# Two row sums moved one quad on, the last maxima unit in front of the last scores, and a copy in front of an exponential

## The chip, the cores and the metric

The kernel runs on the 8 cores of one Trainium2 chip. All cores run the same program on different tokens and exchange nothing. The metric is the device time of one execution in microseconds (us), taken on the slowest core.

## The reference

Two batches of 1024 tokens of width 128 go through one "sandwich" layer: multi-query attention with 16 heads (one shared 64-wide head that is both key and value, with a learned null key in front), its output projected, layer-normed and added to the input; then a mixture-of-experts feed-forward (8 experts of 352 hidden units, top 2, and a shared expert), also layer-normed and added.

```python
q  = (ln(x) @ Wq) per head * 64**-0.5 ;  kv = [null_kv ; ln(x) @ Wkv]
attn = softmax(causal(q @ kv.T))
x  = x + ln((attn @ kv) @ Wout)
h  = ln(x) ; comb = top-2 of softmax(h @ gate_w.T)
y  = sum_e comb[:, e] * swiglu(h, w1[e], w2[e], w3[e]) + swiglu(h, sw1, sw2, sw3)
x  = x + ln(y)
```

## The kernel before

Each core owns 256 query tokens (every fourth token of its batch) and all 1024 keys. The 16 heads are worked off in four **quads** of four heads (q = 0 to 3). The program is written out engine by engine: TensorE (PE), VectorE (DVE), ScalarE (ACT), GpSimd (POOL) and SyncE (SP, which issues the DMAs) each run their own instruction list in order, and wait for each other on semaphores.

Within a quad the attention is cut into **steps**, each up to 1024 columns of scores: quad 0 has steps 0 to 5, quad 1 steps 6 to 10, quad 2 steps 11 to 15, quad 3 steps 16 to 21. For a step, PE makes the scores (`score`, L814; high part L839, low part L843, mask L869 and the edge rows L873 to L875), ACT takes exponentials (L664 into `psums` for the first key tile, L671 into `probs` for the others), PE multiplies them with the values (`weigh`, L883, matmul L897) into the bank `o_ps`, and POOL adds the exponentials up (L421) for the denominators.

While quad q is worked on, PE also makes the **maxima units** of quad q+1: 14 matmuls of 130 to 512 columns (L796), numbered 0 to 13, each followed by a maximum on DVE (L1204 for the masked ones, with a read of the accumulator behind it, L1208 for the others). They go through the three rotating banks of `misc`; a unit takes a bank when the DVE work of the use three places back is done (`take`, L759). After unit 13, DVE folds the parts into `m_all` (L1215), PE turns it (L804, "mt"), and DVE spreads it over rows of `q_hi` (L1229), which the low parts of the next quad's scores read. In the same rotation stand the queries of quad q+2 (L781, "q") and the denominators of quad q-1 (L810, "den"), which DVE then inverts and multiplies into the heads (`normalize`, L1233 to L1253).

Where units stand is a table by position in the quad, `FILL` (L170), for quads 1 and 2. PE's loop (L1031) issues, at position p of quads 1 and 2, first the scores of step p+1, then the first two entries of `FILL[p]` (three where p = 2), then the weighings of `WEIGH_AT[p]`, then the rest of `FILL[p]`. At the last position it issues the high parts of the next quad's first scores, then `FILL[4]` (mt, den), then the low parts, then the weighings. DVE takes the same table in the same order.

Three more places matter. At the turn from one quad to the next, PE may not weigh the new quad's first step before ACT has copied `o_ps` of the old quad into `o_sb` (`take_heads`, L603, called at L679 to L681, behind that first step's exponential), since `o_ps` is one bank. DVE sums the rows of the output weights (`w_sum`, L1330) and of the core's own tokens (`x_sum`, L1332) in front of unit 0 made during quad 1; both are used only after all maxima (L1370, L1371, and `x_mean` on ACT, L697). And in quad 1 ACT copies `sel` (L687) between the steps.

Of the kernel before, what the change touches and what calls it, by code (L numbers as in the profile page):

```python
# [61 lines left out]
def sandwich_layer(nc, x_own, x_keys, wq, wide_f, wide_b, wout, w_up, sw2, w2, select, out):  # L62
# [55 lines left out]
    def total(parts):  # L118
        return sum(QH * (t1 - t0) for _, t0, t1 in parts)

    def others(s):

        return [part for part in steps[s][1] if part[0]]
# [6 lines left out]
    def edge_groups(s):  # L130

        q = steps[s][0]
        if s == start[q + 1] - 1:
            return (KB // 2, KB) if q == QUADS - 1 else (0, KB)
        return (0, KB // 2) if s == LQ + BLOCK_STEPS - 1 else None
# [31 lines left out]

    WARM = (16, 3, 3, 8)
    WARM_LOADED, WARM_UNITS = (0, 4, 8), (4, 7, 8)
    FILL = {0: ["max"] * 5, 1: ["max"] * 3 + ["q"], 2: ["max"] * 5, 3: ["max"], 4: ["mt", "den"]}  # L170
    UNITS_AHEAD = 3

    def fill_of(q):
        if q == QUADS - 1:
            return {0: [("den", q - 1, 0)]}
        made, count = {}, 0
        for pos, kinds in (FILL if q else FIRST_FILL).items():
            made[pos] = []
            for kind in kinds:
                if kind == "den":  # L180
                    if q > 0:
                        made[pos].append(("den", q - 1, 0))
                elif kind == "q":
                    if q + 2 < QUADS:
                        made[pos].append(("q", q + 2, 0))
                else:
                    made[pos].append((kind, q + 1, count if kind == "max" else 1))
                    count += kind == "max"
        assert count == U
        return made  # L190
# [21 lines left out]
    with ExitStack() as ctx:  # L212
        def sb(name, shape, dt=F32):
            return ctx.enter_context(nc.sbuf_tensor(name, shape, dt))

        def sem(name):
            return ctx.enter_context(nc.semaphore(name))
# [33 lines left out]
        o_sb = sb("o_sb", [P, 2, HALF])  # L251
# [41 lines left out]
        o_ps = ctx.enter_context(nc.psum_tensor("o_ps", [P, CH], F32))  # L293
# [25 lines left out]
        av_done, o_copied, summed, sums_ready = sem("av_done"), sem("o_copied"), sem("summed"), sem("sums_ready")  # L319
# [26 lines left out]
        def step_cols(s):  # L346
            return scores[:, s % 2, :, :].rearrange("p b n -> p (b n)")
# [203 lines left out]
        def _(act):  # L551
# [22 lines left out]
            def high_queries(q):  # L574

                bank = pairs_of(query_bank(q))
                act.wait_ge(q_filled, q + 1)
                if q == 0:
                    act.wait_ge(rows_cleared, 1)
                for odd in range(2 if q else 1):  # L580
                    act.activation(queries_of(rounded_queries(q), q, odd)[0:DH], bank[odd * DH:(odd + 1) * DH], ACT.Copy
                                   ).then_inc(q_high, 1)

            def high_experts(c):
                act.wait_ge(up_loaded[c], 16)
                act.activation(wu_hi[:, :, chunk(c)], wu_raw[:, c % NRAW, :, :], ACT.Copy).then_inc(up_high, 1)  # L586

            def high_down(n):

                if n == 0:  # L590
                    act.wait_ge(down_loaded, DOWN_LOADS)

                    act.wait_ge(q_filled, QUADS)
                i0, i1 = DOWN_CUT[n]
                rows = PIECES[i0][1]
                act.activation(down_hi[0:rows, i0:i1, :], down_w[0:rows, i0:i1, :], ACT.Copy).then_inc(down_high, 1)

            def take_heads(q, src, dst):

                if q >= 2:  # L600

                    act.wait_ge(o_done, q - 1)
                act.activation(dst, src, ACT.Copy).then_inc(o_copied, 1)  # L603
# [50 lines left out]

            for s, (q, parts) in enumerate(steps):
                pos, first = place[s], 0
                act.wait_ge(scores_ready, s + 1)
                if parts[0][0] == 0:
                    _, t0, t1 = parts[0]
                    if q >= 2 and t0 == 0:  # L660

                        act.wait_ge(den_filled, q - 1)
                    first = QH * (t1 - t0)
                    done = act.activation(psums[:, q % 2, QH * t0:QH * t1], step_cols(s)[:, 0:first], ACT.Exp)  # L664
                if others(s):
                    if step_no[s] >= NPB:

                        old = slot_step[step_no[s] - NPB]
                        act.wait_ge(av_done, old + 1)
                        act.wait_ge(summed, sums_after[old])  # L670
                    done = act.activation(probs[:, step_no[s] % NPB, 0:total(parts) - first],  # L671
                                          step_cols(s)[:, first:total(parts)], ACT.Exp)
                done.then_inc(probs_ready, 1)
                if edge_groups(s):
                    e0, e1 = (QH * g for g in edge_groups(s))
                    act.activation(probs_edge[:, q % 2, e0:e1],
                                   step_cols(s)[0:KB, total(parts):total(parts) + e1 - e0], ACT.Exp
                                   ).then_inc(edge_ready, 1)
                if pos == 0 and q:  # L679
                    act.wait_ge(av_done, s)  # L680
                    take_heads(q - 1, o_ps[:], o_sb[:, (q - 1) % 2, :])  # L681
                for kind, of, _ in fill_of(q).get(pos - 1, []):
                    if kind == "q":
                        high_queries(of)
                if s == SEL_AT:
                    act.wait_ge(sel_loaded, 16)
                    act.activation(sel[:].rearrange("e g n -> e (g n)"), sel_raw, ACT.Copy).then_inc(sel_ready, 1)  # L687
                for c in HIGH_AT.get(s, ()):
                    high_experts(c)
                for n in DOWN_AT.get(s, ()):  # L690
                    high_down(n)
                if s == BLOCK_STEPS - 1:
                    high_queries(1)
# [476 lines left out]
        def _(dve):  # L1170
            links = [0]

            def link(ins):

                links[0] += 1
                ins.then_inc(vec, 1)
                dve.wait_ge(vec, links[0])
# [10 lines left out]
            def low_queries(q):  # L1188
                bank = pairs_of(query_bank(q))
                for odd in range(2):  # L1190
                    part = queries_of(q_split, q, odd)
                    dve.wait_ge(q_high, 2 * q + odd + 1)
                    dve.tensor_tensor(part[DH:P], bank[odd * DH:(odd + 1) * DH], part[0:DH].bitcast(F32),  # L1193
                                      ALU.subtract).then_inc(q_low, 1)
# [15 lines left out]
            def whole_maxima(q, groups=slice(0, KB), n=U):  # L1210
                dve.wait_ge(unit_max, U * q + n)
                if q or groups.start:

                    dve.wait_ge(mt_filled, q + 1 if q else 1)
                dve.tensor_reduce(m_all[:, groups], m_part[:, groups, :], AX_X, ALU.max).then_inc(m_ready, 1)  # L1215
# [108 lines left out]
            spread_rows(0, 1)  # L1324
            low_queries(1)
            for q in range(QUADS - 1):
                if q == 1:

                    dve.wait_ge(wout_loaded, 16)
                    link(dve.tensor_reduce(w_sum[:], wout_sb[:], AX_X, ALU.add))  # L1330
                    dve.wait_ge(own_loaded, 16)
                    dve.tensor_reduce(x_sum[:], x_sb[:], AX_X, ALU.add).then_inc(x_summed, 1)  # L1332
                    dve.wait_ge(x_summed, 1)
                work = [use for pos, made in sorted(fill_of(q).items()) for use in made]
                for use in [use for use in work if use[0] == ("den" if q else "q")]:

                    work.remove(use)
                    work.append(use)
                for kind, of, i in work:
                    if kind == "q":  # L1340
                        low_queries(of)
                    elif kind == "max":
                        maxima(of, i)
                        if i == U - 1:
                            whole_maxima(of)
                    elif kind == "mt":
                        for half in range(2):
                            spread_rows(of, half)
                    elif kind == "den":
                        normalize_quad(of)  # L1350
# [171 lines left out]
```

## Time and profile before

Three runs: 125.36, 125.67 and 126.33 us; the median is 125.67 us.

| | us |
|---|---|
| median of the runs | 125.67 |
| the profiled execution's own time | 125.27 |
| its span on the slowest core (core 7) | 123.5 |
| spans of the eight cores | 122.4 to 123.5 |
| PE busy | 115.1 (93% of the span) |
| DVE busy | 91.7 (74%) |
| POOL busy | 79.7 (65%) |
| ACT busy | 77.4 (63%) |

The granted TensorE clock is 0.991 to 0.996 of full speed on all cores. The span is what lies between the first and the last instruction; the profiled execution took 125.27 us, 1.8 us more than its span. Times inside the trace count from the span's start. The stretches: up to about 34 us loading, normalisation, keys, values and quad 0; from 34 to 50.4 us the end of quad 0 and most of quad 1; to 65.3 us quad 2; to about 83 us quad 3; then the projection, the norms and the experts.

### The profile page before, as it was taken

How to read it: one execution, taken by the hardware profiler on the slowest of the kernel's cores; microseconds unless marked ns; L12 is line 12 of the kernel's file. 1: busy time of each engine (PE TensorE's matmuls, PEld its weight loads, DVE VectorE, ACT ScalarE, POOL GpSimd, SP SyncE). 2: the span in 40 equal slices, each digit the busy share in tenths (PEclk: the TensorE clock that was granted, in tenths of full speed). 3: DMA queues.
4: the chain of work that ended last, by engine and by line, in shares of the span. 5: the costliest groups of instructions: out<-in, count | busy, mean ns of one | idle time of the engine just before them, and what ended most of it. 6: DMA issues, size and time to landing. Idle time of an engine off the chain costs nothing.

```text
span 123.5 us, 2357 instructions; the slowest of 8 cores (122.4 to 123.5 us)
## 1 busy us (share of the span) xinstructions
PE 115.1 (93%) x795; PEld 82.9 (67%) x795; DVE 91.7 (74%) x251; ACT 77.4 (63%) x166; POOL 79.7 (65%) x82
## 2 busy tenths in 40 slices
PE   6998999999999889899998999999899999999960
PEld 2346667676855755366664576787499999998940
DVE  5695598887869866766868994685558499999913
ACT  4066895838389481258764533275857999965681
POOL 7012970698999999934989367086360899957700
PEclk9999999999999999999999999999999999999998
DMA  2899999248122350400000000000000000000001
GB/s 83 207 221 299 224 321 358 114 126 186 23 42 90 55 155 0 88 0 5 0 0 0 0 0 5 3 0 0 0 5 0 0 0 0 5 3 0 0 0 43
DMA packets 4463, 8.21 MB, mean 67 GB/s; under 512 B 412, under 2 KB 3676, under 8 KB 4324
## 3 DMA queue, kind: packets, MB, share of 16 engines
q1 hardware_dynamic: 4452, 8.07, 24.1%
q8 instruction: 6, 0.10, 0.3%
q14 instruction: 5, 0.04, 0.1%
HBM read 7.15 MB, written 0.13 MB: 59 GB/s over the span
## 4 chain that ended last, share of the span: by engine, by line
PE 69%; POOL 12%; issue 7%; ACT 5%; DVE 4%; POOLq 1%; DVEq 0%
PE o_ps L897 12%; POOL probs L547 12%; PE misc L796 10%; PE misc L954 8%; PE scores L843 7%; PE scores L839 6%; PE scores L1114 4%; PE misc L897 3%; PE misc L810 2%; PE misc L781 2%; PE scores L954 2%; PE misc L945 2%; PE scores L869 1%; PE misc L804 1%; DVE q_split L1193 1%
## 5 line engine op out<-in xcount | busy, mean ns | idle before, releaser
L421 POOL TENSOR_TENSOR psums<-psums,probs 128x512 f32<-128x512 f32 (+6 forms) x27 | 29.9, 1108 | 9.0 <-ACT probs L671 3.6
L671 ACT ACTIVATE probs<-scores 128x512 f32<-128x512 f32 (+3 forms) x20 | 15.3, 769 | 14.6 <-PE scores L869 6.4
L547 POOL TENSOR_TENSOR probs<-probs,comb_wide 128x256 f32<-128x256 f32 x22 | 18.4, 869 | 6.6 <-ACT comb_wide L742 4.5
L1204 DVE CUSTOM_DVE_ANT_0 misc<-misc,wideb_sb 128x258 f32<-128x258 f32 (+2 forms) x32 | 14.6, 470 | 4.8 <-PE misc L796 4.6
L482 POOL TENSOR_TENSOR wu_lo<-wu_raw,wu_hi 128x752 fp32r<-128x752 f32 x8 | 14.2, 1788 | 3.4 <-ACT wu_hi L586 3.4
L1420 DVE TENSOR_TENSOR q_split<-probs,q_hi 128x256 fp32r<-128x256 f32 (+1 forms) x24 | 15.3, 658 | 0.8 <-ACT q_hi L730 0.8
L839 PE MATMUL scores<-q_split,keys_both 128*128 128x512 f32 (+3 forms) x48 | 15.7, 358 | 0.0
L1208 DVE TENSOR_REDUCE m_part<-misc 128x1 f32<-128x384 f32 (+2 forms) x24 | 13.0, 554 | 3.3 <-PE misc L796 3.2
L843 PE MATMUL scores<-q_hi,keys_both 128*128 128x512 f32 (+3 forms) x48 | 14.9, 353 | 0.0
L897 PE MATMUL o_ps<-probs,v_sb 128*64 128x256 f32 (+6 forms) x108 | 12.0, 352 | 0.0
L796 PE MATMUL misc<-keys_both,q_split 128*128 128x258 f32 (+5 forms) x42 | 11.5, 362 | 0.5 <-DVE q_split L1193 0.5
L730 ACT ACTIVATE q_hi<-probs 128x256 fp32r<-128x256 f32 (+1 forms) x24 | 9.4, 414 | 2.6 <-POOL probs L547 2.6
L664 ACT ACTIVATE psums<-scores 128x512 f32<-128x512 f32 (+1 forms) x6 | 4.4, 740 | 10.3 <-PE scores L869 6.4
L954 PE MATMUL misc<-key_scale 128*128 128x512 bf16 x31 | 9.7, 482 | 1.0 <-POOL eps_sb L471 1.0
L843 PEld LDWEIGHTS scores<-q_hi,keys_both 128*128 128x128 f32 x48 | 8.8, 188 | 2.6 <-issue 1.6
L1414 DVE TENSOR_TENSOR probs<-xk_sb,scores 128x256 f32<-128x256 f32 (+1 forms) x23 | 9.2, 410 | 1.4 <-ACT xk_sb L719 1.4
L1114 PE MATMUL scores<-xo_hi,wu_hi 128*128 128x256 f32 (+1 forms) x46 | 9.6, 289 | 0.6 <-DVE xo_hi L1386 0.4
L897 PEld LDWEIGHTS o_ps<-probs,v_sb 128*64 128x64 f32 x108 | 6.5, 136 | 4.9 <-issue 3.0
L839 PEld LDWEIGHTS scores<-q_split,keys_both 128*128 128x128 f32 x48 | 8.7, 189 | 1.5 <-issue 0.4
L796 PEld LDWEIGHTS misc<-keys_both,q_split 128*128 128x128 f32 x42 | 6.7, 189 | 4.2 <-issue 2.4
L719 ACT ACTIVATE xk_sb<-scores 128x256 f32<-128x256 f32 (+1 forms) x23 | 8.5, 379 | 1.3 <-DVE probs L1414 0.5
L1114 PE MATMUL scores<-xo_hi,wu_lo 128*128 128x256 f32 (+1 forms) x46 | 9.1, 280 | 0.0
(195 smaller groups left out, 262.2 us busy)
## 6 DMA issues: line engine op xcount, KB each, us to landing
wu_raw<-w_up SPq DMA_DIRECT2D x8, 376.0 KB, 6.8
down_w<-w SPq DMA_DIRECT2D x1, 1408.0 KB, 13.0
q_hi<-q_split SPq DMA_DIRECT2D x3, 256.0 KB, 5.2
wout_sb<-wout SPq DMA_DIRECT2D x1, 512.0 KB, 9.8
heads_out<-select SPq DMA_DIRECT2D x1, 504.0 KB
psums<-wq SPq DMA_DIRECT2D x1, 384.0 KB, 6.3
xk_sb<-x_keys SPq DMA_DIRECT2D x2, 128.0 KB, 3.2
xk_sb<-x_keys SPq DMA_DIRECT2D x1, 256.0 KB, 4.5
```

The costliest lines, as they stand in the source:

```text
L421: eng.tensor_tensor(acc, acc, probs[:, step_no[s] % NPB, off:off + w], ALU.add).then_inc(summed, 1)
L482: pool.tensor_tensor(wu_lo[:, :, chunk(c)], wu_raw[:, c % NRAW, :, :], wu_hi[:, :, chunk(c)].bitcast(F32), ALU.subtract).then_inc(up_low, 1)
L547: pool.tensor_tensor(hidden[0:rows, i % NH, :], hidden[0:rows, i % NH, :], comb_wide[0:rows, gate, :], ALU.mult).then_inc(scaled, 1)
L671: done = act.activation(probs[:, step_no[s] % NPB, 0:total(parts) - first], step_cols(s)[:, first:total(parts)], ACT.Exp)
L796: mm = pe.matmul(bank[:, 0:n], queries_now[:, g * P:(g + 1) * P], k_hi[:, c0:c0 + n], start=True, stop=True)
L839: pe.matmul(dst, k_hi[:, kb * P:(kb + 1) * P], q_split[:, q % QB, cols], start=first, stop=False, skip_group_check=True)
L843: return pe.matmul(dst, k_lo[:, kb * P:(kb + 1) * P], q_hi[:, par, cols], start=False, stop=True, skip_group_check=True)
L897: mm = pe.matmul(bank[odd * DH:(odd + 1) * DH, dst], v_sb[:, kb, :], parity_of(src, odd), start=kb == 0 and (t0 == 0 or q == QUADS - 1), s ...
L954: pe.matmul(bank.rearrange("p (j n) -> p j n", j=CH // P), some, some.unsqueeze(1).broadcast_to([P, CH // P, P]), start=True, stop=True, s ...
L1114: mm = pe.matmul(up_bank(i)[0:rows, m, :], weights[:, m, c0:c0 + rows], tokens[:], start=m == 0 and weights is wu_hi and tokens is xo_hi, ...
L1204: dve.tensor_tensor_reduce(out=bank, in0=bank, in1=maskn[:, 3 * P + 2 - n:], scale=1.0, scalar=LOWEST, op0=ALU.add, op1=ALU.max, accum_out ...
L1420: dve.tensor_tensor(hidden_lo[0:rows, i % NHS, :], hidden[0:rows, i % NH, :], hidden_hi[0:rows, i % NHS, :].bitcast(F32), ALU.subtract).th ...
```

## The change

Three edits. `FILL` gives quads 1 and 2 six units at position 2 and none at position 3, so that unit 13 comes in front of the scores of the quad's last step and no longer behind them. ACT copies `o_ps` of quad 0 before the first exponential of quad 1, not after it; quads 2 and 3 keep the old place. DVE forms `w_sum` and `x_sum` in front of the maxima that it takes during quad 2, not quad 1.

```diff
-    FILL = {0: ["max"] * 5, 1: ["max"] * 3 + ["q"], 2: ["max"] * 5, 3: ["max"], 4: ["mt", "den"]}
+    FILL = {0: ["max"] * 5, 1: ["max"] * 3 + ["q"], 2: ["max"] * 6, 3: [], 4: ["mt", "den"]}
...
             for s, (q, parts) in enumerate(steps):
                 pos, first = place[s], 0
+                if pos == 0 and q == 1:
+                    act.wait_ge(av_done, s)
+                    take_heads(q - 1, o_ps[:], o_sb[:, (q - 1) % 2, :])
                 act.wait_ge(scores_ready, s + 1)
...
-                if pos == 0 and q:
+                if pos == 0 and q > 1:
                     act.wait_ge(av_done, s)
                     take_heads(q - 1, o_ps[:], o_sb[:, (q - 1) % 2, :])
...
             for q in range(QUADS - 1):
-                if q == 1:
+                if q == 2:
 
                     dve.wait_ge(wout_loaded, 16)
                     link(dve.tensor_reduce(w_sum[:], wout_sb[:], AX_X, ALU.add))
                     dve.wait_ge(own_loaded, 16)
                     dve.tensor_reduce(x_sum[:], x_sb[:], AX_X, ALU.add).then_inc(x_summed, 1)
```

PE at the end of quad 1, before: the scores of the last step close with the 8-row edge matmuls, then comes unit 13 (the 258-column row), then the high parts of the next scores and the turn of `m_all`.

```order
L875 MATMUL scores<-wideb_sb 8x32
L796 MATMUL misc<-keys_both,q_split 128x258
L839 MATMUL scores<-q_split,keys_both 128x512 x2
L804 MATMUL misc<-wide_sb,m_all 8x128
L810 MATMUL misc<-psums,key_scale 64x512 x2
```

And in the changed kernel, where line numbers of PE are three higher:

```order
L878 MATMUL scores<-wideb_sb 8x32
L842 MATMUL scores<-q_split,keys_both 128x512 x2
L807 MATMUL misc<-wide_sb,m_all 8x128
L810 MATMUL misc<-psums,key_scale 64x512 x2
```

Unit 13 has gone from between the edge matmuls and the high parts; it now stands right behind unit 12, in front of the last step's scores. The same holds at the end of quad 2.

ACT at the turn from quad 0 to quad 1, before: the copy of `sel`, the first exponential of quad 1, the copy of the heads, the next exponential.

```order
L687 ACTIVATE sel<-heads_out 72x1792
L664 ACTIVATE psums<-scores 128x1024
L603 ACTIVATE o_sb<-o_ps 128x512
L671 ACTIVATE probs<-scores 128x1024
L586 ACTIVATE wu_hi<-wu_raw 128x2x376
```

And in the changed kernel:

```order
L690 ACTIVATE sel<-heads_out 72x1792
L603 ACTIVATE o_sb<-o_ps 128x512
L667 ACTIVATE psums<-scores 128x1024
L674 ACTIVATE probs<-scores 128x1024
L586 ACTIVATE wu_hi<-wu_raw 128x2x376
```

The copy has moved past one exponential; nothing else on ACT moved.

DVE in front of unit 0 made in quad 2, in the changed kernel: the inversion of quad 0's denominators and their product with the heads, then the two sums, then the first unit. Before, the two sums stood one quad earlier, behind the low parts of the queries of quad 2 (L1193), and the product was followed by the unit directly.

```order
L1240 STREAM_TRANSPOSE den_t<-misc 128x512
L1242 RECIPROCAL inv_16<-den_t 128x16
L1245 STREAM_TRANSPOSE inv<-inv_16 128x512
L1256 TENSOR_TENSOR heads_out<-o_sb,inv 128x512
L1333 TENSOR_REDUCE w_sum<-wout_sb 128x8
L1335 TENSOR_REDUCE x_sum<-x_sb 128x2
L1207 ISA misc,m_part<-misc,wideb_sb 128x130
```

## Rows read from the trace of the kernel before

**Rows 1.** The page: the chain that ended last, shares by engine.

```profile
PE 69%; POOL 12%; issue 7%; ACT 5%; DVE 4%; POOLq 1%; DVEq 0%
```

**Rows 2.** Longest waits of PE, 34 to 75 us: waiter <- releaser: us, times, longest.

```profile
PE misc L804 <- DVE m_all L1215: 0.7, 2, 0.3
PE misc L796 <- DVE q_split L1193: 0.5, 1, 0.5
PE misc L781 <- DVE m_part L1208: 0.4, 1, 0.4
```

**Rows 3.** Timeline of PE, quad 0 to 1: start, us, instruction [idle before <-releaser].

```profile
36.21 0.29 PE L904 MATMUL o_ps<-probs_edge,v_edge 8*64 8x16 f32 x4
...
38.22 0.47 PE L796 MATMUL misc<-keys_both,q_split 128*128 128x130 f32 x2
38.93 1.08 PE L897 MATMUL o_ps<-psums,v_sb 128*64 128x512 f32 x4 [0.24 <-ACT o_sb L603]
...
40.57 0.39 PE L839 MATMUL scores<-q_split,keys_both 128*128 128x512 f32 x1
```

**Rows 4.** Timeline of ACT at the same turn.

```profile
35.07 1.69 ACT L687 ACTIVATE sel<-heads_out 72x1792 fp32r<-72x1792 f32 x1
37.27 1.03 ACT L664 ACTIVATE psums<-scores 128x1024 f32<-128x1024 f32 x1 [0.52 <-PE scores L869]
38.20 0.59 ACT L603 ACTIVATE o_sb<-o_ps 128x512 f32<-128x512 f32 x1
38.67 1.03 ACT L671 ACTIVATE probs<-scores 128x1024 f32<-128x1024 f32 x1
```

**Rows 5.** Timeline of PE at the next turn, quad 1 to 2.

```profile
55.58 0.47 PE L796 MATMUL misc<-keys_both,q_split 128*128 128x130 f32 x2
55.98 1.08 PE L897 MATMUL o_ps<-psums,v_sb 128*64 128x512 f32 x4
...
57.52 0.40 PE L839 MATMUL scores<-q_split,keys_both 128*128 128x512 f32 x1
```

**Rows 6.** Timeline of DVE at the first turn: sums, unit 0, unit 1.

```profile
37.83 1.22 DVE L1330 TENSOR_REDUCE w_sum<-wout_sb 128x8 f32<-128x1024 f32 x1
...
39.54 0.30 DVE L1204 CUSTOM_DVE_ANT_0 misc<-misc,wideb_sb 128x130 f32<-128x130 f32 x1
...
39.76 0.47 DVE L1204 CUSTOM_DVE_ANT_0 misc<-misc,wideb_sb 128x258 f32<-128x258 f32 x1
```

**Rows 7.** Timeline of DVE at the next turn: heads, unit 0, unit 2.

```profile
53.99 0.69 DVE L1253 TENSOR_TENSOR heads_out<-o_sb,inv 128x512 f32<-128x512 f32 x1
55.92 0.30 DVE L1204 CUSTOM_DVE_ANT_0 misc<-misc,wideb_sb 128x130 f32<-128x130 f32 x1 [1.24 <-PE misc L796]
...
57.48 0.57 DVE L1204 CUSTOM_DVE_ANT_0 misc<-misc,wideb_sb 128x386 f32<-128x386 f32 x1 [0.81 <-PE misc L796]
```

**Rows 8.** Timeline of DVE, end of quad 1: units 11, 12, then 13.

```profile
48.52 1.02 DVE L1208 TENSOR_REDUCE m_part<-misc 128x1 f32<-128x384 f32 x2 [0.95 <-PE misc L796]
49.70 0.43 DVE L1204 CUSTOM_DVE_ANT_0 misc<-misc,wideb_sb 128x258 f32<-128x258 f32 x1 [0.16 <-PE misc L796]
```

**Rows 9.** Timeline of PE, end of quad 1: last step's scores, and the turn.

```profile
48.49 0.39 PE L839 MATMUL scores<-q_split,keys_both 128*128 128x512 f32 x1
...
50.45 0.39 PE L804 MATMUL misc<-wide_sb,m_all 128*8 128x128 f32 x2 [0.33 <-DVE m_all L1215]
```

**Rows 10.** Timeline of DVE, end of quad 2: unit 13.

```profile
64.54 0.43 DVE L1204 CUSTOM_DVE_ANT_0 misc<-misc,wideb_sb 128x258 f32<-128x258 f32 x1 [0.15 <-PE misc L796]
```

**Rows 11.** Timeline of DVE in quad 1: units 5, 6, the queries' low part.

```profile
42.06 0.56 DVE L1208 TENSOR_REDUCE m_part<-misc 128x1 f32<-128x384 f32 x1 [0.34 <-PE misc L796]
42.54 0.42 DVE L1204 CUSTOM_DVE_ANT_0 misc<-misc,wideb_sb 128x258 f32<-128x258 f32 x1
...
44.32 1.41 DVE L1193 TENSOR_TENSOR q_split<-misc,q_split 64x512 fp32r<-64x512 f32 x2 [0.88 <-ACT q_split L581]
```

**Rows 12.** Timeline of POOL, the adds of quad 2.

```profile
57.20 2.66 POOL L421 TENSOR_TENSOR psums<-psums,probs 128x896 f32<-128x896 f32 x2 [3.56 <-ACT probs L671]
```

## The prediction

> **What bounds the kernel now.** I read the chain of work that ended last first: 69% of the span lies on PE [rows 1], and between 34 and 75 us, the stretch the three edits touch, PE is busy almost throughout. So a moved instruction of another engine is worth only what PE waits for it. The waits of PE in that stretch say how much there is: twice for DVE's `m_all` (0.7 us together), once for the low part of the queries (0.5), once for the maximum of unit 5 (0.4) [rows 2], and once for ACT's copy of the heads (0.24) [rows 3]. The timelines by engine then tell which of these the edits reach, and the turn from quad 1 to quad 2 [rows 5] serves as the yardstick for the turn from quad 0 to quad 1 [rows 3]: the same PE instructions, but without a late copy and without sums in front of the maxima. All eight cores show these waits within 0.02 us, so the slowest core moves with the others. The sum is made against the profiled execution's 125.27 us, which is 0.40 below the median of the runs, 125.67.
>
> **The copy in front of the exponential (term 1).** PE starts the first weighing of quad 1 at 38.93, 0.71 us after units 0 and 1 (38.22), with 0.24 idle that the copy ended [rows 3]. A quad later the same distance is 55.98 - 55.58 = 0.40 [rows 5]. If the copy is in time, 0.31 us goes. Is it? The copy needs the last weighing of quad 0, whose edge matmuls end at 36.21 + 0.29 = 36.50 [rows 3], and ACT, which ends the copy of `sel` at 35.07 + 1.69 = 36.76 and then sits idle 0.52 until the scores are there at 37.27 [rows 4]. A copy keeps the next exponential off for 38.67 - 38.20 = 0.47 [rows 4], less than the 0.52 of that gap. So the exponential stays at about 37.27 and ends at 38.30. PE began 38.93 - (38.20 + 0.59) = 0.14 after the copy's end, so it could begin at 38.44, and is ready itself only at 38.22 + 0.40 = 38.62. PE is then last, with 0.18 to spare. **Gain 0.31.** Behind the waiting copy on ACT stand only the exponentials; the following one comes up to 0.2 us earlier, which nobody on PE waits for. At worst ACT has no room in the gap; then both, in either order, end where they do now and the gain is nothing.
>
> **The sums, where they leave (term 2).** They hold DVE from 37.83 to the start of unit 0 at 39.54, 1.71 us [rows 6]. That DVE gets free 1.7 us sooner is not the gain. PE is touched only at unit 4, which needs the bank of unit 1: from the start of the weighing to the next scores PE takes 40.57 - 38.93 = 1.64 [rows 3], against 57.52 - 55.98 = 1.54 a quad later [rows 5]. **Gain 0.10.** Behind it, DVE has already caught up: it idles 0.34 for PE before unit 5, and 0.88 for ACT before the queries' low part [rows 11]. So the waits of 0.4 and 0.5 in [rows 2] are loops through three banks and through ACT, and they stay.
>
> **The sums, where they arrive (term 3).** DVE finishes quad 0's heads at 53.99 + 0.69 = 54.68, and idles 1.24 before unit 0 [rows 7]. The sums push unit 0 to 54.68 + 0.03 + 1.71 = 56.42, 0.50 late. Unit 1 would start 0.22 later (39.76 - 39.54, [rows 6]) at 56.64, which is 0.66 after the weighing's start at 55.98. In quad 1 the same distance was 39.76 - 38.93 = 0.83, and it cost 0.10. Being 0.17 better, it costs nothing, with 0.07 to spare; unit 2 cannot start before 57.48 anyway [rows 7], and unit 1 is over at about 56.64 + 0.52 = 57.16 (the 0.47 of its row and some for the accumulator's read). **Cost 0**, bounds 0 and 0.10 (the cost in quad 1); without the idle time it would be up to 0.50. The heads, the units and PE all hang on the same turn of `m_all`, so the distances keep when that moves. POOL, idle 3.56 before the adds of quad 2 [rows 12], has slack too.
>
> **Unit 13 in front of the last scores (term 4, twice).** PE does the same matmuls, so nothing is saved by the move as such. What counts is `m_all`: DVE idles 0.16 for unit 13's matmul in quad 1 [rows 8], 0.15 in quad 2 [rows 10]. Now the matmul starts where the scores started, 48.49 [rows 9], and even at the 0.47 that two units took [rows 3] is done by 48.96, long before DVE gets there. When is DVE free? Units 5 and 6 show a 384-column maximum followed at once by the next work: 42.54 - 42.06 = 0.48 from start to start [rows 11]. Units 11 and 12 start at 48.52 [rows 8], so unit 13 starts at 48.52 + 0.96 = 49.48 instead of 49.70. From there to PE's turn at 50.45 [rows 9] is 0.75, and becomes 50.23. **Gain 0.22 each, 0.44.** The ceiling is the idle of PE, 0.33 each [rows 9]; the floor is 0.06, worked out under the small rival. The scores of the last step, and ACT's exponential of them, come some 0.2 us later at most (half of the 0.40 that two units take, [rows 5]). They are weighed only behind the turn at 50.45 [rows 9], the denominators and the low parts, which covers that delay. If the cover were gone, it would cost those 0.2 us in each quad.
>
> On the start-to-start time the Trainium skill, page "VectorE: DVE Perf Modes", section "The DRAIN you can't avoid", says that the next instruction does not start until the pipeline is empty. With the full 0.56 that the row of unit 5 shows [rows 11] for each, unit 13 would start at 49.64, the gain would be 0.06 per quad, and the whole sum 0.53 instead of 0.85. The rows speak against it, by 0.08 us per instruction, so I keep 0.22; it is the small rival below, worked out from rows there.
>
> **Sum.** 0.31 + 0.10 + 0 + 0.44 = 0.85. The rest hangs on semaphores behind PE: quad 3, the projection and the experts move forward as one piece. 125.27 - 0.85 = 124.42 for an execution like the profiled one; for the median, 125.67 - 0.85 = **124.8 us**, 0.7% less. A measurement of this kernel tells about 1% from no change, 1.26 us, so I expect this to count as within 1%.
>
> **The rivals.**
>
> *Smaller gain: DVE does not overlap, or ACT's gap is too tight.* If DVE takes unit 13 only when units 11 and 12 are wholly over (48.52 + 1.02 = 49.54, [rows 8]) term 4 is 0.16 each, and at 0.56 a piece 0.06 each. If also the copy does not fit its 0.52 gap, since 0.05 is a thin margin, term 1 shrinks, down to nothing only beyond 0.49 of delay. Against it: PE has 0.18 to spare. Sums: 0.53 with the slower DVE, 0.2 with both, so 125.1 to 125.5.
>
> *Larger gain: the loops give way too.* If DVE, freed early, also ended the waits for unit 5's maximum (0.4) and the queries' low part (0.5) [rows 2], the sum would be 1.75, and the median 123.9. Against it: DVE already waits for others before both [rows 11].
>
> *Slower: the sums block the maxima of quad 3.* In their new place they stand behind the longest DVE piece of a turn. If unit 0's delay of 0.50 grows, PE waits at unit 4, then at each unit that needs a bank, one for one. It decides from 0.07 beyond my estimate, and the kernel is slower than now only if DVE is more than 0.92 us later than I expect (0.07 + 0.85). For 1% slower it takes 2.2 us. For it: the margin of 0.07 is the thinnest here. Against it: durations of these instructions repeat closely between quads. At 1 us of extra delay the median would be 125.75.
>
> *Nothing changes at all:* the gains reappear as a wait at the next unit or the next exponential. For it: PE idles elsewhere in loops whose length PE does not set. Against it: those loops begin at a PE instruction, so they move with it. 125.7.
>
> **How the numbers follow.** Forecast (0.65 to 1.0 gained) 0.62; smaller gain 0.18; nothing 0.08; larger gain 0.07; slower 0.05. The range takes the forecast and both sides' near cases: 124.2 (all ceilings: 0.31 + 0.10 + 0.66 = 1.07, and 0.4 for how medians of few runs scatter) to 125.5 (only 0.2 gained). Faster by over 1% needs the larger gain, or the ceilings with a lucky median: 0.10. Slower by over 1% needs 2.2 us of DVE delay: 0.03. Within 1%: 0.87.
>
> **What would show it.** Term 1: ACT's copy at about 36.8, no idle PE before the first weighing of quad 1, and 0.40 between units 0 and 1 and that weighing. Term 2: 1.54 from there to the next scores. Term 3: the sums at 54.7 less what was gained before, and again 1.54 in quad 2. Term 4: DVE without idle time before unit 13, and PE's wait before the turn down from 0.33 to about 0.11 in both quads. The waits before the queries (0.4) and before unit 10 (0.5) unchanged. Wrong would be: a new wait of PE in quad 2 behind unit 3, a wait of the first exponential behind the copy, or a span after the turn to quad 3 that differs from the one before.

## The result, and the profile after

The changed kernel takes 124.70 us (median of seven runs, 124.37 to 124.83) against 125.67 before; the ratio is 0.9929, with a 95% interval of 0.9907 to 0.9951. That is faster by 0.7%, less than the 1% that the prediction set as its bound, and 0.1 us from the predicted 124.8. Now and then one execution of a kernel runs with a granted clock of about 0.82 to 0.90 on cores of one die and takes 135 to 138 us (three did here: two of the kernel before, one of the kernel with POOL made to wait), and the ratios and times below leave these out.

| | before | after |
|---|---|---|
| profiled execution, us | 125.27 | 124.77 |
| its span, slowest core | 123.5 (core 7) | 123.0 (core 4) |
| spans of the cores | 122.4 to 123.5 | 121.5 to 123.0 |
| PE waits on other engines that the profile names, 34 to 75 us | four kinds | two kinds |

The spans are a poor measure of a change this small, since the cores begin quad 1 at different times: unit 0 of quad 1 starts on PE between 36.9 and 38.5 us in the profile after, between 37.0 and 38.2 before. Distances inside the trace repeat far better. I therefore cut the middle of the kernel at eight starts on PE, into seven stretches A to G: unit 0 of quad 1, the first weighing of quad 1, the scores behind it, the turn of `m_all`, the first weighing of quad 2, the scores behind it, the turn again, and the projection. Each number is a difference of two start times in PE's timeline, averaged over cores 0 to 7, and a core differs from the average by at most 0.03 us, except for 0.05 in the stretch that the text below takes up:

| us | A: unit 0 to weighing, quad 1 | B: to next scores | C: to the turn | D: to weighing, quad 2 | E: to next scores | F: to the turn | G: to the projection | sum |
|---|---|---|---|---|---|---|---|---|
| before | 0.72 | 1.63 | 9.89 | 5.53 | 1.53 | 7.78 | 10.85 | 37.94 |
| after | 0.40 | 1.53 | 9.64 | 5.53 | 1.59 | 7.54 | 10.85 | 37.09 |
| change | -0.32 | -0.10 | -0.25 | 0 | +0.06 | -0.24 | 0 | -0.85 |

Behind the projection 47.3 to 47.6 us follow in either kernel, so nothing is given back later. The 0.85 agrees with the 0.97 between the medians: the 95% interval of the ratio is 0.0022 wide to either side, which is 0.28 us. The scores of each quad's last step come later than before, as unit 13 now stands ahead of them, and that costs nothing: D and G are unchanged.

The waits of PE after (waiter, releaser, us, times, longest), core 4, answer to [rows 2]:

```profile
PE misc L799 <- DVE q_split L1196: 0.5, 1, 0.5
PE misc L784 <- DVE m_part L1211: 0.3, 1, 0.3
```

The waits for `m_all` and for the copy of the heads are no longer named; the two loops of quad 1 have stayed. ACT at the first turn, for [rows 4]:

```profile
35.31 1.69 ACT L690 ACTIVATE sel<-heads_out 72x1792 fp32r<-72x1792 f32 x1
37.02 0.60 ACT L603 ACTIVATE o_sb<-o_ps 128x512 f32<-128x512 f32 x1
37.52 1.03 ACT L667 ACTIVATE psums<-scores 128x1024 f32<-128x1024 f32 x1
```

and PE at the same place, for [rows 3], and at the end of quad 1, for [rows 9]:

```profile
38.47 0.48 PE L799 MATMUL misc<-keys_both,q_split 128*128 128x130 f32 x2
38.87 1.08 PE L900 MATMUL o_ps<-psums,v_sb 128*64 128x512 f32 x4
...
40.40 0.40 PE L842 MATMUL scores<-q_split,keys_both 128*128 128x512 f32 x1
...
49.25 0.72 PE L842 MATMUL scores<-q_split,keys_both 128*128 128x512 f32 x2
50.04 0.39 PE L807 MATMUL misc<-wide_sb,m_all 128*8 128x128 f32 x2
```

The copy fills ACT's idle time, the weighing stands 0.40 behind unit 0, and the profile names no wait in front of the turn at L807. A gap of 50.04 - (49.25 + 0.72) = 0.07 us is still there. DVE at the end of quad 1 (for [rows 8]) and in front of unit 0 of quad 2 (for [rows 7]):

```profile
48.35 1.02 DVE L1211 TENSOR_REDUCE m_part<-misc 128x1 f32<-128x384 f32 x2 [0.95 <-PE misc L799]
49.29 0.43 DVE L1207 CUSTOM_DVE_ANT_0 misc<-misc,wideb_sb 128x258 f32<-128x258 f32 x1
...
53.58 0.94 DVE L1256 TENSOR_TENSOR heads_out<-o_sb,inv 128x512 f32<-128x512 f32 x1
54.44 1.20 DVE L1333 TENSOR_REDUCE w_sum<-wout_sb 128x8 f32<-128x1024 f32 x1
55.67 0.42 DVE L1335 TENSOR_REDUCE x_sum<-x_sb 128x2 f32<-128x256 f32 x1
56.13 0.30 DVE L1207 CUSTOM_DVE_ANT_0 misc<-misc,wideb_sb 128x130 f32<-128x130 f32 x1
```

Unit 13 follows units 11 and 12 after 0.94 us, without idle time. PE's turn comes 50.04 - 49.29 = 0.75 behind the start of its maximum, as before (50.45 - 49.70, [rows 8] and [rows 9]), so the turn still hangs on DVE. And one thing that no term of the prediction had: the product of the heads takes 0.94 us, where it took 0.69 in [rows 7] (0.92 to 0.99 on the eight cores, 0.69 on all of them before). In the same time POOL did this:

```profile
52.17 1.79 POOL L482 TENSOR_TENSOR wu_lo<-wu_raw,wu_hi 128x752 fp32r<-128x752 f32 x1
```

### The profile page after: what moved, and what is told of

Same layout as the page of the kernel before. It is cut to its first block, busy times and chain, and to the rows that moved or that the text cites. A ratio compares the mean times of both kernels' runs of the same rounds, so it can differ in the third digit from the quotient of the medians.

```text
span 123.0 us, 2357 instructions; the slowest of 8 cores (121.5 to 123.0 us)
## 1 busy us (share of the span) xinstructions
PE 115.2 (94%) x795; PEld 83.1 (68%) x795; DVE 91.3 (74%) x251; ACT 77.5 (63%) x166; POOL 79.9 (65%) x82
## 4 chain that ended last, share of the span: by engine, by line
PE 68%; POOL 12%; issue 6%; DVE 6%; ACT 5%; POOLq 1%; DVEq 0%
PE o_ps L900 12%; POOL probs L547 12%; PE misc L799 9%; PE misc L957 8%; PE scores L846 7%; PE scores L842 7%; PE scores L1117 4%; PE misc L900 3%; PE misc L813 2%; PE misc L784 2%; PE scores L957 2%; DVE m_part L1211 2%; PE misc L948 2%; PE scores L872 1%; PE misc L807 1%
## 5 line engine op out<-in xcount | busy, mean ns | idle before, releaser
L799 PE MATMUL misc<-keys_both,q_split 128*128 128x258 f32 (+5 forms) x42 | 10.9, 356 | 0.5 <-DVE q_split L1196 0.5
```

Source lines behind the costliest of these rows:

```text
L799: mm = pe.matmul(bank[:, 0:n], queries_now[:, g * P:(g + 1) * P], k_hi[:, c0:c0 + n], start=True, stop=True)
```

## The experiments

Three questions were asked: what each edit is worth alone, whether the 0.06 us of stretch E is a collision of DVE and POOL or the sums' own length, and whether the remaining waits of quad 1 can be had. "Sum" is the time from unit 0 of quad 1 to the projection, as in the table above. Where a single time is given for a kernel, it is that of one execution, and it says little below 0.5 us.

### Each edit alone

**The copy alone.** The kernel before, with

```diff
+                if pos == 0 and q == 1:
+                    act.wait_ge(av_done, s)
+                    take_heads(q - 1, o_ps[:], o_sb[:, (q - 1) % 2, :])
                 act.wait_ge(scores_ready, s + 1)
...
-                if pos == 0 and q:
+                if pos == 0 and q > 1:
```

> The kernel before with the copy of the heads in front of the exponential at the turn to quad 1, nothing else. My theory: terms 1 and 2 are tied. The first weighing comes 0.31 us sooner (0.40 instead of 0.71 behind unit 0), but unit 4 still needs unit 1's maximum, which stands behind the two sums on VectorE, so the stretch from that weighing to the next scores grows from 1.64 to about 1.95 us, and from unit 0 to those scores it stays at 2.35: gain 0. Rival (terms are independent, as the prediction added them): 0.40 and 1.64, a gain of 0.31.

Measured: stretch A 0.41, B 1.93, A and B together 2.34 against 2.35; the sum is 37.93 against 37.94, and the execution took 125.44 us beside 125.46 for the kernel before. PE and DVE on core 0:

```profile
37.94 1.08 PE L900 MATMUL o_ps<-psums,v_sb 128*64 128x512 f32 x4
38.95 1.09 PE L799 MATMUL misc<-keys_both,q_split 128*128 128x386 f32 x3
39.87 0.39 PE L842 MATMUL scores<-q_split,keys_both 128*128 128x512 f32 x1
```

```profile
38.40 0.42 DVE L1335 TENSOR_REDUCE x_sum<-x_sb 128x2 f32<-128x256 f32 x1
38.85 0.30 DVE L1207 CUSTOM_DVE_ANT_0 misc<-misc,wideb_sb 128x130 f32<-128x130 f32 x1
39.07 0.47 DVE L1207 CUSTOM_DVE_ANT_0 misc<-misc,wideb_sb 128x258 f32<-128x258 f32 x1
```

The three units take 0.92 from their start to the scores (38.95 to 39.87), since the third waits for unit 1's maximum at 39.07, and that stands behind the sums. The copy is in time and gains nothing by itself.

**The sums alone.** The kernel before, with

```diff
-                if q == 1:
+                if q == 2:
                     dve.wait_ge(wout_loaded, 16)
```

> The kernel before with the two sums moved one quad on, nothing else. My theory: the stretch from the first weighing of quad 1 to the next scores falls from 1.64 to 1.54 us (gain 0.10) and the weighing stays 0.71 behind unit 0. At the turn to quad 2 the product of the heads starts when GpSimd has finished its wide subtraction, so it takes 0.69 us and not the 0.94 of the changed kernel, and from the weighing to the next scores it stays 1.54 instead of 1.57 to 1.64: no cost. Rival (the cost comes from the sums themselves): 1.57 or more here too.

Measured: B 1.53, A unchanged at 0.72, E 1.54; sum 37.84; 125.42 us. The gain is 0.10 as expected, and it is a clean 0.10, for the product of the heads begins behind POOL's subtraction and takes 0.69.

**The unit alone.** The kernel before, with

```diff
-    FILL = {0: ["max"] * 5, 1: ["max"] * 3 + ["q"], 2: ["max"] * 5, 3: ["max"], 4: ["mt", "den"]}
+    FILL = {0: ["max"] * 5, 1: ["max"] * 3 + ["q"], 2: ["max"] * 6, 3: [], 4: ["mt", "den"]}
```

> The kernel before with unit 13 in front of the last scores in quads 1 and 2, nothing else. My theory: the stretches that end at the turn of the maxima fall by 0.25 us each, from 7.78 to 7.53 (from the queries' matmuls on) and from 7.78 to 7.54 (from the second scores of quad 2 on), gain 0.50, whatever the other two edits do. Rival (the sooner turn in the changed kernel came partly from VectorE being freed of the sums): less than 0.25 in quad 1, 0.25 in quad 2.

Measured: C 9.64 against 9.89, F 7.53 against 7.78; sum 37.43, a gain of 0.50; 125.08 us. It does not depend on the other two edits.

The three alone make 0 + 0.10 + 0.50 = 0.60. Together they make 0.85: the copy's 0.31 appears only when the sums have left, and 0.06 is lost at E.

### What holds the product of the heads

**POOL's subtraction moved behind the adds of step 12.** The changed kernel, with

```diff
-        LOW_ON_POOL = {3: 2, 5: 3, 8: 4, 10: 5}
+        LOW_ON_POOL = {3: 2, 5: 3, 8: 4, 12: 5}
```

> The changed kernel with GpSimd's wide subtraction of chunk 5 moved from the end of quad 1 to behind the adds of step 12, so that GpSimd is idle when VectorE multiplies the heads at the turn to quad 2. My theory: that product took 0.94 instead of 0.69 us because it began beside the subtraction; here it takes 0.69, the sums start 0.25 sooner and the stretch from the first weighing of quad 2 to the next scores falls from 1.57-1.64 to 1.54. GpSimd's chain of adds in quad 2 ends 1.8 us later, still about 0.5 us ahead of the denominators, so nothing else moves: gain 0.05. Rival (the product is longer for another reason, such as where PE or ScalarE stand): 0.94 and 1.59 stay.

Measured: the product takes 0.69, and E falls to 1.53, as expected. But my statement that nothing else moves was wrong: G grows from 10.85 to 12.07, the sum is 38.24, and the execution took 125.52 us. PE waited 1.12 us for the heads at the projection. POOL and DVE on core 0 show why:

```profile
68.07 0.60 POOL L515 TENSOR_TENSOR psums<-psums,probs_edge 8x32 f32<-8x32 f32 x1
68.63 1.77 POOL L482 TENSOR_TENSOR wu_lo<-wu_raw,wu_hi 128x752 fp32r<-128x752 f32 x1
```

```profile
67.73 0.82 DVE L1256 TENSOR_TENSOR heads_out<-o_sb,inv 128x512 f32<-128x512 f32 x1
68.47 3.02 DVE L1269 SCALAR_TENSOR_TENSOR wout_sb<-w_sum,wout_sb 128x1024 f32<-128x1024 f32 x1
```

Centring the output weights took 3.02 us, where it took 1.21 in the changed kernel. It ends at 71.49, 1.09 us behind the end of POOL's next subtraction (70.40), as if it had begun only there. POOL's small addition, in turn, took 0.60 instead of 0.26. So I had moved a collision and not removed it.

**POOL made to wait for the product.** The changed kernel, with

```diff
+                if s == 10:
+                    pool.wait_ge(o_done, 1)
                 if s in LOW_ON_POOL:
```

> The changed kernel, GpSimd's subtraction of chunk 5 waiting for VectorE's product of the heads of quad 0, nothing else. My theory: the product takes 0.69 instead of 0.94, the stretch from the weighing to the next scores of quad 2 falls from about 1.59 to 1.54, and the sums of rows beside the subtraction keep their 1.21 and 0.42, as each reads one input from SBUF. From unit 0 to the projection 37.04 instead of 37.09. Rival (any work of VectorE is held up by GpSimd): the sums take longer and the stretch grows past 1.59.

Measured: the product 0.69, E 1.53, sum 37.03, 0.06 less than the changed kernel; 124.61 us. The sums ran beside the subtraction and kept their length:

```profile
52.90 0.69 DVE L1258 TENSOR_TENSOR heads_out<-o_sb,inv 128x512 f32<-128x512 f32 x1
53.50 1.21 DVE L1335 TENSOR_REDUCE w_sum<-wout_sb 128x8 f32<-128x1024 f32 x1
54.75 0.42 DVE L1337 TENSOR_REDUCE x_sum<-x_sb 128x2 f32<-128x256 f32 x1
```

```profile
53.67 1.81 POOL L482 TENSOR_TENSOR wu_lo<-wu_raw,wu_hi 128x752 fp32r<-128x752 f32 x1 [2.11 <-DVE heads_out L1258]
```

This shows that the whole 0.06 at E is the collision: with the same sums in the same place it is gone. It also shows how much room the sums had. Without the collision unit 1's maximum starts 0.53 us behind the weighing (average of the cores). In the changed kernel it starts 0.75 to 0.83 behind, and there E is longer than that distance by 0.80 or 0.81 on every core. E could stay at 1.53 up to a distance of about 0.73, so the room was 0.20.

**The sums made longer.** The changed kernel, `w_sum` formed twice:

```diff
                     link(dve.tensor_reduce(w_sum[:], wout_sb[:], AX_X, ALU.add))
+                    link(dve.tensor_reduce(w_sum[:], wout_sb[:], AX_X, ALU.add))
```

> The changed kernel with the sum of the output weights' rows taken twice (1.2 us more of VectorE in front of unit 0 in quad 2; the result is the same). My theory: VectorE is already 0.02 to 0.1 us too late there, so the delay passes to PE one for one: from the first weighing of quad 2 to the next scores about 1.59 + 1.23 = 2.8 us, everything else as in the changed kernel. Rival (that stretch has slack behind unit 4 and the small excess of 0.05 is something else): under 2.0.

Measured: E 2.83, 1.24 more than in the changed kernel, for 1.24 us more on DVE; sum 38.34; 125.88 us. The delay reaches PE one for one. So in the changed kernel the new place of the sums has no slack left at all, which was the slower rival's condition.

### The two waits that stayed

**Unit 10 between two weighings.** The changed kernel, with quad 1's position 2 issued as

```diff
-                    make(q, pos, slice(0, ahead))
-                    weigh_steps()
-                    make(q, pos, slice(ahead, None))
+                    if q == 1 and pos == 2:
+                        make(q, pos, slice(0, 2))
+                        weigh(start[q] + 1)
+                        make(q, pos, slice(2, 3))
+                        weigh(start[q] + 2)
+                        make(q, pos, slice(3, None))
```

(and the old three lines otherwise).

> The changed kernel, in quad 1 with unit 10 moved behind the weighing of step 7, so that PE weighs while VectorE finishes the low part of the queries. PE's wait of 0.50 us before unit 10 goes, and the stretch from the queries to the turn of the maxima falls by 0.78, from 7.53 to 6.75. But GpSimd's queue is full in quad 1 and does not move. My theory: VectorE's product of the heads, with two inputs in SBUF, stands still while GpSimd's wide subtraction runs; it now begins 0.78 sooner beside it and takes about 1.7 us instead of 0.94, the sums behind it come no sooner, and from the weighing to the next scores in quad 2 the time grows from 1.59 to about 2.4: net gain 0. Rival (the product is only slowed by a fixed 0.25): 1.6, net gain 0.75.

Measured: C 9.21, 0.43 less, where I expected 0.78 less; E 2.00, 0.41 more; sum 37.07 against 37.09; 124.66 us. The wait for the queries' low part is gone, and 0.02 us of the gain arrives. The product took 1.36 us on core 0, beside a subtraction that ended at 51.72 + 1.79 = 53.51:

```profile
51.72 1.79 POOL L482 TENSOR_TENSOR wu_lo<-wu_raw,wu_hi 128x752 fp32r<-128x752 f32 x1
```

```profile
52.70 1.36 DVE L1263 TENSOR_TENSOR heads_out<-o_sb,inv 128x512 f32<-128x512 f32 x1
```

The gain in C was smaller than expected since the split has a price. From the first of the three units to unit 11 PE needed 2.98 here (44.02 to 47.00 in the rows below), and 2.65 for the same work unsplit in quad 2 of the changed kernel (59.88 to 62.53): 0.33 for two more changes between units and weighings. On the eight cores the two figures are 2.97 to 3.00 and 2.63 to 2.66.

```profile
44.02 0.65 PE L799 MATMUL misc<-keys_both,q_split 128*128 128x386 f32 x2
44.59 1.09 PE L900 MATMUL o_ps<-probs,v_sb 128*64 128x448 f32 x8
45.61 0.44 PE L799 MATMUL misc<-keys_both,q_split 128*128 128x386 f32 x1
45.98 1.08 PE L900 MATMUL o_ps<-probs,v_sb 128*64 128x384 f32 x8
47.00 0.74 PE L799 MATMUL misc<-keys_both,q_split 128*128 128x384 f32 x3
```

**The queries early as well.** The table's position 1 becomes

```diff
-    FILL = {0: ["max"] * 5, 1: ["max"] * 3 + ["q"], 2: ["max"] * 6, 3: [], 4: ["mt", "den"]}
+    FILL = {0: ["max"] * 5, 1: ["max"] * 2 + ["q", "max"], 2: ["max"] * 6, 3: [], 4: ["mt", "den"]}
```

and the slices in quad 1's position 2 are (0, 1), (1, 3) and (3, None).

> As weigh_between, and the queries of quad 3 in front of unit 7, not behind it, and units 9 and 10 behind the weighing of step 7, so that both waits of PE in quad 1 go (0.34 before the queries, 0.50 before unit 10, 1.3 us with what hides inside the rows). From the second scores of quad 1 to the turn of the maxima: 9.64 falls to about 8.35. My theory: since GpSimd's subtraction holds the product of the heads until it is over, none of it reaches quad 3: from the weighing to the next scores of quad 2 about 2.9 us. Rival (fixed 0.25): 1.6, net gain 1.3.

Measured: C 8.67, 0.97 less (1.29 expected, short by the same 0.3); E 2.55, 0.96 more; sum 37.09, to the hundredth that of the changed kernel; 124.80 us. The product took 1.88 us:

```profile
51.90 1.88 DVE L1263 TENSOR_TENSOR heads_out<-o_sb,inv 128x512 f32<-128x512 f32 x1
```

**The same, with POOL waiting for the product.**

> As queries_early, with GpSimd's subtraction of chunk 5 made to wait until VectorE's product of the heads of quad 0 is done (it then runs in GpSimd's idle time, beside sums with one input in SBUF each). My theory: the product takes 0.69, the stretch from the weighing to the next scores of quad 2 is 1.54, and the whole 1.3 us gained in quad 1 arrives: 37.1 from unit 0 to the projection falls to 35.75, 1% faster than the changed kernel, about 123.3 us. Rival (the order of GpSimd and VectorE does not matter): the same as queries_early.

Measured: C 8.67, E 1.54, sum 36.06, so the 0.97 arrives, and the 0.06 with it (35.75 was expected; the missing 0.3 is the shortfall of C in the run before). The time is 123.66 us (median of four, 123.62 to 123.76), a ratio of 0.9847 to the kernel before (0.9830 to 0.9863). POOL's subtraction took the idle time in front of the adds of quad 2:

```profile
51.73 0.69 DVE L1265 TENSOR_TENSOR heads_out<-o_sb,inv 128x512 f32<-128x512 f32 x1
```

```profile
52.50 1.81 POOL L482 TENSOR_TENSOR wu_lo<-wu_raw,wu_hi 128x752 fp32r<-128x752 f32 x1 [1.14 <-DVE heads_out L1265]
54.96 2.12 POOL L421 TENSOR_TENSOR psums<-psums,probs 128x896 f32<-128x896 f32 x1 [0.65 <-ACT probs L676]
```

**Both kernels on one chip.** The changed kernel and the last one again:

> The changed kernel itself, so that it and the next kernel are timed on one chip. All theories: 0.993 of the kernel before, with 0.40, 1.53 and about 1.59 us for the three short stretches, and the two turns 0.25 us sooner each.

> The kernel with both waits of quad 1 taken away and GpSimd's subtraction behind the product, again. It should repeat 36.07 us from unit 0 to the projection, 1.02 less than the changed kernel, and about 0.985 of the kernel before against 0.993 for the changed kernel on the same chip.

Measured: the changed kernel 124.79 us, ratio 0.9917 (0.9885 to 0.9949), with A 0.40, B 1.53, C 9.64, E 1.58 and F 7.53; the other 123.72 us (median of four, 123.09 to 124.19), ratio 0.9807 (0.9748 to 0.9867), with 36.06 us again from unit 0 to the projection. It beats both kernels: the two intervals do not meet.

## Why the prediction was right, and where its steps missed

The time came out as forecast, and each wait that the edits were to shorten is the one that got shorter. Two steps did not hold as written, one of them two errors that largely cancelled. Step by step:

- **What bounds it.** That only PE's waits count held. The sum of 0.85 in the stretch that the edits touch is what all cores show, and nothing behind the projection changed.
- **Term 1, the copy: size right, condition missed.** 0.31 was predicted and stretch A gave 0.32. But the step "Gain 0.31" looked at ACT and at PE's readiness alone. The copy by itself is worth 0.01, for the next thing on PE that waits, unit 4, was fixed by the sums on DVE. Terms 1 and 2 added up rightly only because both edits were made. The yardstick of quad 2 hid this, since there neither of the two stood in the way.
- **Term 2, the sums leave: right.** 0.10 predicted and measured, alone and together.
- **Term 3, the sums arrive: mis-sized, 0 predicted, 0.06 measured**, inside the stated 0 to 0.10. Two errors of opposite sign stand behind the small miss, and that they nearly cancelled is luck. The first is the margin of 0.07, which was 0.20. The prediction let the sums begin 0.69 + 0.03 = 0.72 behind the start of the product; with POOL out of the way they begin 53.50 - 52.90 = 0.60 behind it, and so unit 1's maximum starts 0.53 behind the weighing and not 0.66. The second is the sentence that the distances keep because all hang on the turn of `m_all`. POOL does not hang on it: its queue is full through quad 1, with no idle time above 0.17 us between 34 us and the end of its subtraction, before and after. As PE and DVE came 0.67 us sooner (0.32, 0.10 and 0.25), the product slid from just behind POOL's subtraction to beside its end and grew by 0.25. That used up the 0.20 and left the 0.06. The sentence that POOL "has slack too" read the idle time behind the subtraction and overlooked the instruction ahead of it.
- **Term 4, unit 13: right, a little low.** 0.22 per quad predicted, 0.25 and 0.24 measured: units 11 and 12 took 0.94 from start to unit 13, where I had 0.96. I expected 0.11 of PE's wait at the turn to remain; 0.07 is there as a gap that the profile does not list. The section "The DRAIN you can't avoid" of the Trainium skill's page "VectorE: DVE Perf Modes" says that the next instruction does not start until the pipeline is empty, but also that one that is not held starts earlier; the prediction used only the first half, which would have given 0.06 per quad. The trace agrees with the second: two reductions with a duration of 0.55 each were passed after 0.94.
- **The rivals.** The smaller gain is out by term 4. The larger one is out too: the loops kept their waits (0.34 and 0.50), and it took a reordering of PE to remove them. "Nothing changes" is what the copy alone does, and what both reorderings do while POOL stays where it is. The slower rival's mechanism is real, one for one beyond the margin, and the margin was used up already; only its size, 0.06, kept it harmless.

## What to carry to other kernels

Before adding up the terms of several edits, ask of each what is the next wait on the same engine: a gain of 0.31 us was nothing until another edit moved the work behind that wait. A stretch that shifts does not shift alone; look for the engine whose queue is full and stays where it is, and for which instruction of the others will now lie beside which of its own. Where a gain is clearly there in one stretch and exactly gone in the next, look for such a collision; here one wait on the engine with slack freed 1.0 us.

## What the runs showed of the hardware

Two kinds of DVE instruction with two inputs in SBUF, the product of the heads and the centring of the output weights, were held up beside POOL's wide subtraction, and the product ended a fixed time behind it. The ends of POOL's instruction and of the product of the heads, by the rows above and two more of the same kind:

| kernel, core | POOL ends | product starts | product takes | product ends behind POOL |
|---|---|---|---|---|
| changed kernel, 4 | 53.96 | 53.58 | 0.94 | 0.56 |
| unit 10 between, 0 | 53.51 | 52.70 | 1.36 | 0.55 |
| queries early, 0 | 53.22 | 51.90 | 1.88 | 0.56 |
| POOL waits, 0 | runs later | 52.90 | 0.69 | none |

On all eight cores of the first three kernels the product ends 0.55 or 0.56 behind POOL.

The Trainium skill, page "SBUF — State Buffer", section "SBUF: two separate sides", says that a DVE instruction with two SBUF inputs and a GpSimd instruction that reads SBUF share a pair of ports, that whichever starts first holds it for its whole length, and that the other is blocked. The trace agrees: a constant 0.55 behind POOL's end, however early the product began, and sums with one input that kept 1.21 and 0.42 beside the same subtraction. The 0.55 is 0.14 less than the 0.69 that the product takes alone; why, no run here shows. I had not weighed the rule in the prediction, because before the change the two did not overlap, by 53.99 - 53.65 = 0.34 us at this turn. But the trace of the kernel before showed the collision at the next one, from quad 2 to quad 3 (core 7):

```profile
67.22 1.78 POOL L482 TENSOR_TENSOR wu_lo<-wu_raw,wu_hi 128x752 fp32r<-128x752 f32 x1
```

```profile
68.83 0.73 DVE L1253 TENSOR_TENSOR heads_out<-o_sb,inv 128x512 f32<-128x512 f32 x1
```

The product took 0.73 and not 0.69, and ended 69.56 - 69.00 = 0.56 behind POOL. The changed kernel lengthens it there too, to 0.94 on core 4, which costs nothing, as G is unchanged.

The second surprise was smaller: on PE the split with two more changes between the 128-wide unit matmuls and the 64-wide weighings took 0.33 us more, about 0.17 a change, out of the 0.78 expected from it. That the changes cost this is read from the two stretches; what makes up the price was not tried.
